# The experts' second product as three float32r products, in a macaron transformer block

## The edit

The second product, 128x512 by 512x256 for each tile, becomes three products of parts in float32r. Gelu's result g is written in float32, ScalarE copies it to a float32r tile (the high part), and VectorE subtracts that from g (the low part). w2 is split in the same way: the high part lies where the attention's stacks of one parity lay, the low part replaces w2 in place. TensorE adds up high x high, high x low and low x high; low x low is left out. The split of w2 is 16 VectorE instructions in the last attention turn, the one that has no scores for maxima left. VectorE's bias add is gone: ScalarE adds b1 as the Gelu's bias, in four instructions of 128 columns, one for each chunk of 128 features. The stage has four slots of depth, and w1 and the parts of g have three buffers. The stacks are now allocated for the whole program. The bias b2 has a semaphore of its own.

```diff
@@ -748,6 +751,18 @@
             POST = {1: divide(0), 2: divide(1), 8: logits, 9: compare_experts, 10: rank_experts,
                     11: weigh_experts, 13: place}
 
+            def split_w2(g):
+
+                if g == 0:
+                    dve.wait_ge(w2_loaded, 16 * (nth + 1))
+                    dve.wait_ge(sce_filled, (END - 1) * SC)
+                part = slice(g // 2 * FC * D, (g // 2 + 1) * FC * D)
+                if g % 2 == 0:
+                    dve.tensor_copy(W2HI[:, part], W2[:, part]).then_inc(w2hi_ready, 1)
+                else:
+                    dve.wait_ge(w2hi_ready, nth * E + g // 2 + 1)
+                    dve.tensor_tensor(W2LO[:, part], W2[:, part], W2HI[:, part], ALU.subtract).then_inc(w2lo_ready, 1)
+
             def turn(e, s, f, p, par=None):
                 s_last = Steps(dve, dve_scm, e * HALVES + 1, A_SCM) if e is not None else None
                 s_scm = Steps(dve, dve_scm, s * HALVES, A_SCM) if s is not None else None
...
@@ -774,6 +789,8 @@
                             split_maxima(s, 0, s_scm, i % HQ)
                         if e is not None and g == G_LAST + 4 and i % HQ == 1:
                             evacuate_mT(e, 1)
+                        if e is not None and s is None and i % HQ == 2:
+                            split_w2(g)
                         if s is not None and g == G_FIRST + 2 and i % HQ == 0:
                             evacuate_mT(s, 0)
                 for steps in (s_last, s_scm, s_front, s_post):
...
@@ -1041,8 +1059,10 @@
             return new_sem(f"moe_{name}")
 
         XN, XT = sb("xn", [P, 2, RW]), sb("xT", [P, 2, P])
-        W1 = sb("w1t", [P, 2, F])
-        Hb, GT = sb("hb", [P, 2, FC, P]), sb("gT", [P, 2, FC, P])
+        W1 = sb("w1t", [P, 3, F])
+        G = sb("g", [P, 2, FC, P])
+        GHI, GLO = sb("ghi", [P, 3, FC, P], F32R), sb("glo", [P, 3, FC, P], F32R)
+        W2LO = w["w2"][:, :].bitcast(F32R)
         Y = sb("y", [P, 2, D])
         offset, dest = sb("offset", [P, NT]), sb("dest", [P, NT], I32)
         zero, pool_carrier = sb("zero", [P, 1]), sb("pool_carrier", [P, NT])
...
@@ -1094,10 +1115,10 @@
                     j, buf = tile(s, 0)
                     e = pool.value_load(tables[0:1, 0, j:j + 1], min_val=0, max_val=E - 1)
 
-                    wait(pool, h_filled, BASE + j - 1)
-                    pool.tensor_copy(W1[:, buf, :], w["w1"][:, ds(e * F, F)]).then_inc(w1_ready, 1)
-                if tile(s, 2):
-                    j, buf = tile(s, 2)
+                    wait(pool, h_filled, BASE + j - 2)
+                    pool.tensor_copy(W1[:, j % 3, :], w["w1"][:, ds(e * F, F)]).then_inc(w1_ready, 1)
+                if tile(s, 3):
+                    j, buf = tile(s, 3)
 
                     pool.wait_ge(y_ready, BASE + j + 1)
                     pool.tensor_tensor(pool_carrier[:, j:j + 1], zero[:, :], zero[:, :], ALU.add)
...
@@ -1110,10 +1131,18 @@
             for s in SLOTS:
                 if tile(s, 1):
                     j, buf = tile(s, 1)
-                    act.wait_ge(h_ready, BASE + j + 1)
-
-                    wait(act, o_filled, BASE + j - 1)
-                    act.activation(GT[:, buf, :, :], Hb[:, buf, :, :], ACT.Gelu).then_inc(gT_ready, 1)
+                    e = act.value_load(tables[0:1, 0, j:j + 1], min_val=0, max_val=E - 1)
+                    act.wait_ge(h_filled, BASE + j + 1)
+
+                    wait(act, glo_ready, BASE + j - 1)
+                    for f in range(FC):
+                        last = act.activation(G[:, buf, f, :], HB[buf][:, f * P:(f + 1) * P], ACT.Gelu,
+                                              bias=w["b1"][:, ds(e * FC + f, 1)])
+                    last.then_inc(g_ready, 1)
+                    act.wait_ge(g_ready, BASE + j + 1)
+
+                    wait(act, o_filled, BASE + j - 2)
+                    act.activation(GHI[:, j % 3, :, :], G[:, buf, :, :], ACT.Copy).then_inc(ghi_ready, 1)
 
         @block.vector
         def _(dve):
...
@@ -1132,19 +1161,16 @@
                     dve.wait_ge(target_ready, BASE + j + 1)
                     dve.scalar_tensor_tensor(dest[:, j:j + 1], target[:, j:j + 1], KEEP[:, j:j + 1], ASIDE[:, j:j + 1],
                                              ALU.mult, ALU.add).then_inc(dest_ready, 1)
-                if tile(s, 1):
-                    j, buf = tile(s, 1)
-                    e = dve.value_load(tables[0:1, 0, j:j + 1], min_val=0, max_val=E - 1)
-                    wait(dve, gT_ready, BASE + j - 1)
-                    dve.wait_ge(h_filled, BASE + j + 1)
-                    dve.tensor_tensor(Hb[:, buf, :, :], HB[buf].rearrange("p (f t) -> p f t", t=P),
-                                      w["b1"][:, ds(e * FC, FC)].unsqueeze(2).to_broadcast([P, FC, P]),
-                                      ALU.add).then_inc(h_ready, 1)
                 if tile(s, 2):
                     j, buf = tile(s, 2)
+                    wait(dve, o_filled, BASE + j - 2)
+                    dve.wait_ge(ghi_ready, BASE + j + 1)
+                    dve.tensor_tensor(GLO[:, j % 3, :, :], G[:, buf, :, :], GHI[:, j % 3, :, :], ALU.subtract).then_inc(glo_ready, 1)
+                if tile(s, 3):
+                    j, buf = tile(s, 3)
                     e = dve.value_load(tables[0:1, 0, j:j + 1], min_val=0, max_val=E - 1)
                     if j == 0:
-                        dve.wait_ge(w2_loaded, 32 * (nth + 1))
+                        dve.wait_ge(b2_loaded, 16 * (nth + 1))
                     dve.wait_ge(o_filled, BASE + j + 1)
 
                     wait(dve, y_stored[buf], stored(j) - 16)
...
@@ -1161,22 +1187,24 @@
                 if tile(s, 1):
                     j, buf = tile(s, 1)
                     pe.wait_ge(w1_ready, BASE + j + 1)
-                    wait(pe, h_ready, BASE + j - 1)
+                    wait(pe, g_ready, BASE + j - 1)
                     pe.wait_ge(xT_ready, BASE + j + 1)
                     for f in range(FC):
-                        last = pe.matmul(HB[buf][:, f * P:(f + 1) * P], W1[:, buf, f * P:(f + 1) * P], XT[:, buf, :],
+                        last = pe.matmul(HB[buf][:, f * P:(f + 1) * P], W1[:, j % 3, f * P:(f + 1) * P], XT[:, buf, :],
                                          start=True, stop=True)
                     last.then_inc(h_filled, 1)
-                if tile(s, 2):
-                    j, buf = tile(s, 2)
+                if tile(s, 3):
+                    j, buf = tile(s, 3)
                     e = pe.value_load(tables[0:1, 0, j:j + 1], min_val=0, max_val=E - 1)
                     if j == 0:
-                        pe.wait_ge(w2_loaded, 32 * (nth + 1))
+                        pe.wait_ge(w2lo_ready, E * (nth + 1))
                     wait(pe, y_ready, BASE + j - 1)
-                    pe.wait_ge(gT_ready, BASE + j + 1)
+                    pe.wait_ge(glo_ready, BASE + j + 1)
                     for f in range(FC):
-                        last = pe.matmul(OB[buf][:, 0:D], GT[:, buf, f, :], w["w2"][:, ds(e * (FC * D) + f * D, D)],
-                                         start=(f == 0), stop=(f == FC - 1))
+                        of = ds(e * CW2 + f * D, D)
+                        for n, (g, part) in enumerate(((GHI, W2HI), (GHI, W2LO), (GLO, W2HI))):
+                            last = pe.matmul(OB[buf][:, 0:D], g[:, j % 3, f, :], part[:, of],
+                                             start=(f == 0 and n == 0), stop=(f == FC - 1 and n == 2))
                     last.then_inc(o_filled, 1)
 
 
...
@@ -1977,7 +2005,14 @@
         loaded, q_full_loaded, made, zeroed, diag = (
             sem("loaded"), sem("q_full_loaded"), sem("made"), sem("zeroed"), sem("diag"))
 
-        w2_loaded, xr_loaded = sem("w2_loaded"), sem("xr_loaded")
+        w2_loaded, b2_loaded, xr_loaded = sem("w2_loaded"), sem("b2_loaded"), sem("xr_loaded")
+        stacks = sb("stacks", [P, H * S])
+        shared = [stacks[:, 0:H * S // 2], stacks[:, H * S // 2:H * S], sb("shared_v", [P, S // P * H * 32])]
+        given = {
+            "QS": shared[0][0:99, :].bitcast(BF16).rearrange("p (h s) -> p h s", s=S),
+            "KS": shared[1][0:99, :].bitcast(BF16).rearrange("p (h s) -> p h s", s=S),
+            "w2hi": stacks[:, 0:E * FC * D].bitcast(F32R), "w2_loaded": w2_loaded,
+            "V": shared[2][:, :].rearrange("p (t h c) -> p t h c", t=S // P, h=H)}
 
         def load_and_make():
 
...
```

More of the change, by code:

```diff
@@ L20 @@
 F32 = mybir.dt.float32
+F32R = mybir.dt.float32r
 BF16 = mybir.dt.bfloat16
@@ L110, in attend_and_route @@
 def attend_and_route(nc, new_sem, tag, nth, x_in, xr_out, xs, bank, ident, tri, w, scratch, routing, dims,
-                     fold, load_w2, given=None):
+                     fold, load_w2, given):
     B, S, D, H, HD, KPH, E, F = dims
@@ L168, in attend_and_route @@
         q3, k3 = sb("q3", [P, PARTS, S], BF16), sb("k3", [P, PARTS, S], BF16)
[L169 to L172, removed]
+        begun = given["begun"]
```

(25 more changed lines are left out.)

## The computation

```python
x = x + 0.5 * ffn(layernorm(x))
x = x + linear_attention(layernorm(x))
x = x + 0.5 * ffn(layernorm(x))

# in ffn: D = 256, E = 8 experts, two chosen for each token, exact Gelu
h1 = gelu(einsum('bsd,edf->ebsf', mla_out, w1) + b1)     # w1: (8, 256, 512)
h2 = einsum('ebsf,efd->ebsd', h1, w2) + b2               # w2: (8, 512, 256)
moe_out = einsum('bse,ebsd->bsd', combine, h2)
```

## The kernel as it stood

| | |
|---|---|
| time, median of 2 runs | 2105.61 us (2103.41 to 2107.8) |
| profiled execution: its time, its span | 2108.78 us, 2107.0 us |
| TensorE matmul busy (PE) | 1845.9 us, 88% |
| TensorE weight loads (PEld, overlap PE) | 1017.5 us, 48% |
| VectorE busy (DVE) | 1520.1 us, 72% |
| ScalarE busy (ACT) | 923.7 us, 44% |
| GpSimd busy (POOL) | 710.2 us, 34% |
| L1178, second product, both stages | 138.3 + 136.0 us busy, 568 instructions each |

### One profiled run, no edit

One profiled execution on the slowest core, in us unless ns is written; L12 is line 12 of the kernel. 1 busy time (PEld: TensorE's weight loads), 2 busy tenths in 40 slices (PEclk: granted clock), 3 DMA queues, 4 the chain that ended last, 5 costly groups with the idle time before them and its releaser, 6 DMA issues. The chain is left out here.

```text
span 2107.0 us, 39017 instructions
## 1 busy us (share of the span) xinstructions
PE 1845.9 (88%) x12520; PEld 1017.5 (48%) x12520; DVE 1520.1 (72%) x3831; ACT 923.7 (44%) x1694; POOL 710.2 (34%) x871
## 2 busy tenths in 40 slices
PE   4999999999949995899999987899999999589990
PEld 2543333333238884466666655233333332178880
DVE  1678988888446664788888775878888988346665
ACT  1046666666812221444444432166666667512220
POOL 3221333231236664222222143222432331346660
PEclk9679999999969998899999998699999999889995
DMA  8436343332012224111111004436333330123227
GB/s 194 79 51 135 64 76 66 64 62 34 19 62 73 70 73 140 45 41 39 39 39 39 21 2 99 77 62 144 68 65 70 58 65 15 32 94 117 83 69 249
DMA packets 144657, 152.51 MB, mean 72 GB/s; under 512 B 18601, under 2 KB 132777, under 8 KB 144105
## 3 DMA queue, kind: packets, MB, share of 16 engines
q1 hardware_dynamic: 122742, 107.86, 23.2%
q0 software_dynamic: 12928, 34.49, 5.0%
q10 hardware_dynamic: 8787, 7.66, 1.3%
HBM read 86.75 MB, written 58.34 MB: 69 GB/s over the span
## 5 line engine op out<-in xcount | busy, mean ns | idle before, releaser
L635 DVE TENSOR_REDUCE f_M<-bank 128x1 f32<-128x512 f32 x1024 | 672.8, 685 | 167.7 <-PE bank L912 157.6
L539 ACT ACTIVATE f_PT<-bank 128x512 f32<-128x512 f32 x1024 | 565.9, 607 | 265.3 <-PE bank L931 260.5
L912 PE MATMUL bank<-f_KS,f_QS 96*128 96x512 bf16 x768 | 302.5, 399 | 24.1 <-DVE f_M L635 15.7
L931 PE MATMUL bank<-f_QS,f_KS 99*128 99x512 bf16 x768 | 283.5, 386 | 18.9 <-ACT f_PT L539 12.7
L931 PEld LDWEIGHTS bank<-f_QS,f_KS 99*128 99x128 bf16 x768 | 74.7, 100 | 284.9 <-ACT f_PT L539 200.0
L941 PE MATMUL bank<-f_PT,f_V 128*32 128x512 f32 x1536 | 205.2, 604 | 0.0
L1425 POOL TENSOR_TENSOR la_V<-la_VP,gate 128x512 f32<-128x512 f32 x32 | 41.2, 1289 | 309.2 <-ACT la_VP L1490 309.2
L1178 PE MATMUL bank<-f_room,f2m_gT 128*128 x568 | 138.3, 387 | 0.2
L468 POOL DMA_INDIRECT routed_rows<-f_AO,f_rows_i x128 | 123.5, 965 | 42.4 <-issue 42.4
L1178 PE MATMUL bank<-f_room,f1m_gT 128*128 x568 | 136.0, 383 | 0.3
L912 PE MATMUL bank<-shared 96*128 96x512 bf16 x256 | 108.1, 428 | 22.6 <-DVE f_M L635 13.3
(11 more groups left out here) (301 smaller groups left out, 3334.7 us busy)
## 6 DMA issues: line engine op xcount, KB each, us to landing
f_QS<-q_parts SPq DMA_DIRECT2D x144, 64.0 KB
f_KS<-k_parts SPq DMA_DIRECT2D x132, 64.0 KB
f_room<-in_L_ffn_w SPq DMA_DIRECT2D x2, 4096.0 KB, 20.5
fc_rows<-expert_rows SPq DMA_DIRECT2D x16, 512.0 KB, 9.9
xr<-f_xr SPq DMA_DIRECT2D x15, 512.0 KB, 3.2
shared<-expert_rows POOLq DMA_DIRECT2D x14, 512.0 KB, 5.2
q_parts<-f_q SPq DMA_DIRECT2D x15, 384.0 KB, 2.5
k_parts<-f_k SPq DMA_DIRECT2D x15, 384.0 KB, 2.5
```

What stands on the lines that cost most here:

```text
L539: act.activation(PT[:, i % 8, :], score_bank(e, i)[:, :], ACT.Exp).then_inc(probs_ready, 1)
L635: dve.tensor_reduce(M[:, t, h:h + 1], SCM[(a * SC + i) % 3][:, :], AX.X, ALU.max).then_inc(scm_drained, 1)
L912: pe.matmul(SCM[(a * SC + i) % 3][:, :], QS[par][0:K_MAX, h, t * P:(t + 1) * P], KS[par][0:K_MAX, h, :], start=True, stop=True).then_inc(s ...
L931: pe.matmul(score_bank(a, i)[:, :], KS[par][0:K_EXP, h, t * P:(t + 1) * P], QS[par][0:K_EXP, h, :], start=True, stop=True).then_inc(sce_fi ...
```

## Expected

The prediction took TensorE to bound the two expert stages: 2.43 us a tile for 2.79, 142 x 0.36 = 51 us saved, less 6 us for edges, gives 45 us saved and 2060 us; range 2038 to 2102 us.

## On the chip

New time over old: 0.9889, so faster.

The changed kernel takes 2083.57 us, the median of two runs (2083.1 to 2084.03), against 2105.61 us before: ratio 0.9889, 95% interval 0.9871 to 0.9906. That is 22 us faster, about half of what was forecast.

A forecast was written before the change was run, and what follows sets the result against it.

The forecast's parts named there:

- TensorE bounds the stage: Two expert stages: TensorE, busy 197.81 of 200 us, sets the 2.79 us period; VectorE, GpSimd and ScalarE have slack.
- TensorE's work in a tile: Expert stages: weight loads 0.97 us, transpose about 0.11, twelve float32r matmuls 1.35; about 2.4 us a tile on TensorE.
- The strongest way to the other side: Second product: float32r streams at half the rate, a tile takes about 3.6 us, the kernel some 2220 us; no separate chance.
- 2.43 us per tile: Expert stages: the period taken for each tile after the change, so 142 x 0.36 = 51 us saved.
- ScalarE near its limit: Expert stages: four biased Gelus, a 0.63 us copy and reading the expert's number take ScalarE 2.1 to 2.4 us a tile.
- The range: Whole kernel: 2038 to 2102 us around the predicted 2060 us.
- The miss named for its slow end: Expert stages: a ScalarE period near 2.7 us, which leaves the kernel at about 2100 us; no separate chance.
- A gain of over 2%: Whole kernel: faster by over 2%, chance 0.53, against 0.33 within 2% and 0.14 slower by over 2%.
- The costs at the edges: Expert stages' edges: 6 us lost to one more pipeline slot per stage and the split's edges.
- VectorE's split of w2: A turn that VectorE does not limit: 16 instructions of 1,024 columns, some 20 us of VectorE work.

## Looking back

### Why the prediction had the direction right and the size off

The forecast was 2060 us, 45 us saved; the kernel took 2083.6 us for 2105.6, 22 us saved. The main cause: the second product got nearly as short as forecast (1.41 us a tile for 1.35), but about half of the gain was lost to a ring through GpSimd that serves two tiles in one round. A first product waits for GpSimd's copy of w1; the copy stands behind GpSimd's store of a finished tile; the store waits for VectorE's bias add, and this for the second product. One round took 5.25 us, so a tile took 2.63 us. With only that copy issued one tile earlier, into the third buffer that the change had already brought, the kernel took 2052.4 us instead of 2083.6, and a tile 2.42 us in the first stage and 2.48 in the second.

- **TensorE bounds the stage: near enough before, wrong after.** Before the change TensorE's own work and the ring took almost the same time. With the early copy put into the kernel before, nothing could be told from the time, 2103.6 us (ratio 0.999, 0.9975 to 1.0004), and two tiles took 5.53 us for 5.57 (medians). After the change the ring took longer: the same early copy brought 31 us.
- **TensorE's work in a tile: right.** The prediction put twelve float32r matmuls of 256 columns at 0.11 us each, 1.35 us, and a tile at 2.43 us. They step by 0.118 us, twelve in 1.41 us, and TensorE needed 2.42 us a tile in the first stage once the copy no longer held it up. That the sum came out so close is in part luck: the 0.06 us by which the float32r product was put too short are made up by the first product, put at the 0.97 us that its weight loads last, while the second product starts 0.89 us behind it (702.32 to 703.21 us with the early copy). The strongest way to the other side, float32r at half that rate, did not come about.
- **The step that failed: 2.43 us per tile, hence 0.36 us less in each of 142 tiles, 51 us saved.** It took TensorE's sum for the period, on the ground that VectorE, GpSimd and ScalarE had slack. Slack in busy time was there (GpSimd was busy 122 of 180 us), but GpSimd's work lay in series with TensorE's in the ring. The stages gave back 24.6 us: 140 periods, each shorter by 0.17 or 0.18 us.
- **The sign of it was in the trace before.** There a first product started at 703.94 us, and the copy that fed it had ended at 703.89; from 640 to 780 us, 48 of 50 first products started within 0.1 us of the end of their copy. In the waits of the kernel before, from 640 to 810 us, the line stands with a small total:

```profile
PEld bank L1167 <- POOL f1m_w1t L1098: 4.7, 24, 0.5
```

  Its 4.7 us over 61 tiles seem little, but a start right behind its releaser in nearly every tile says that nothing is to spare there. After the change the same line had 9.7 us in 57 tiles; with the copy one tile earlier it is gone.
- **ScalarE near its limit: too high.** The prediction gave four biased Gelus, a copy and the reading of the expert's number 2.1 to 2.4 us. Its Gelus and copy alone come to 1.83 us; the rest, for the reading, had no row, and no run here shows it as a cost. A Gelu's record is 0.368 us long, but four in a row take 1.14 us, because the records overlap; with the copy of 0.63 us that makes 1.77 us, and ScalarE waited for TensorE in every tile.
- **The range: met, but in part by luck.** 2083.6 us lies within the 2038 to 2102 us given. The miss named for its slow end, about 2100 us, was a ScalarE period near 2.7 us; a period above TensorE's own work did come, but from the ring, which the prediction did not name. A gain of over 2%, given a chance of 0.53, did not come; the time fell by 1.1%.
- **The costs at the edges, 6 us: too high.** The stretches outside the two stages became 1.1 us shorter in sum. VectorE's split of w2 took 31 us over both stages (11.4 us of copies, 19.6 us of subtractions), so 15.5 us each where some 20 were estimated, and no stretch outside the stages grew by more than 0.6 us. With float32 back in the second product and all other parts of the change kept, the kernel took 2102.4 us, so those parts weigh little.

The ring shows once more in a run of the changed kernel that left one of the three products out: TensorE had 0.47 us less to do in a tile, 67 us in all, and the kernel took 2057.0 us, 27 us less, so somewhat under half of it showed. The float32r product and the early copy also hang on each other, as this table of medians shows (us):

| | w1 copy behind the store | w1 copy one tile ahead |
|---|---|---|
| float32, the kernel before | 2105.6 | 2103.6 |
| float32r, the changed kernel | 2083.6 | 2052.4 |

The Trainium skill warns in Perfetto Trace Analysis, section Identifying the Most-Contended Engine, that the busy share of matmuls is not a good measure of how close a kernel is to its limit. The trace agrees: TensorE's share went only from 98.9% to 97.7% of the stage while its waits for the w1 copy came to 0.2 us a tile on average.

### What to carry to other kernels

Before a busy engine's work is shortened, follow what releases its first instruction in a tile, back around to that engine, and divide the length of that ring by the tiles it serves; if the quotient is near the period, only a part of the saving will show. An added buffer brings nothing as long as an engine's program order keeps the early work back: here the third w1 buffer brought its gain when the copy was also issued ahead of the store. The Trainium skill, Perfetto Trace Analysis, section Optimization Strategy, advises to find the gaps on the engine that is optimized for and which instruction's semaphore ends them; in this trace those were the 0.22 and 0.24 us ahead of the first product, ended by the w1 copy.

### What the runs showed of the hardware

A float32r matmul of 256 columns left one instruction and one weight load in the records, and a stream of them, each with a weight load of its own, stepped by 0.118 us at full granted clock (701.32 to 702.50 us in the changed kernel, ten steps). The two instructions of a float32 matmul of 256 columns stepped by about 0.21 us each. So three float32r products (1.41 us) are shorter than one float32 product (about 1.7 us), by 0.3 us.

The Trainium skill, TensorE: Matmul & The Clock Gate, section Back-to-back issue gap, gives 262 cycles for 256 columns at the full clock of 2.4 GHz, an estimated 0.109 us; that is its gap for an isolated matmul, and it says that in a stream of weight loads and matmuls both set the spacing. The stream measured here steps by 0.118 us, 8% longer.
